# Causal mask of the key-side scores: a select by GpSimd on the exponentials in place of mask products on TensorE

**Profiler page.** One profiled execution on the slowest core, in us unless ns is written; L12 is line 12 of the kernel. 1 busy time (PEld: TensorE's weight loads), 2 busy tenths in 40 slices (PEclk: granted clock), 3 DMA queues, 4 the chain that ended last, 5 costly groups with the idle time before them and its releaser, 6 DMA issues.

```text
span 430.8 us, 6349 instructions; the slowest of 8 cores (428.5 to 430.8 us)
## 1 busy us (share of the span) xinstructions
PE 396.4 (92%) x2415; PEld 256.7 (60%) x2415; DVE 234.5 (54%) x330; ACT 222.3 (52%) x330; POOL 140.0 (33%) x91
## 2 busy tenths in 40 slices
PE   0859989999999999999899899999999999899996
PEld 0648554444444645557677665565567788688885
DVE  3746877847577774353483887663515345332121
ACT  1522345566547367667236247349865545454541
POOL 4170404704802540750000000003353937544432
PEclk9969699999999999999999999999999999999999
DMA  7275660000000000602406062001310310010001
GB/s 174 122 160 133 147 146 2 0 2 0 2 0 0 2 2 6 144 1 57 92 0 148 2 156 89 2 1 27 99 49 2 97 27 0 2 49 2 1 0 49
DMA packets 12029, 21.42 MB, mean 50 GB/s; under 512 B 2400, under 2 KB 2400, under 8 KB 11872
## 3 DMA queue, kind: packets, MB, share of 16 engines
q1 hardware_dynamic: 12000, 21.02, 19.6%
HBM read 7.38 MB, written 1.05 MB: 20 GB/s over the span
## 4 chain that ended last, share of the span: by engine, by line
PE 77%; DVE 10%; ACT 5%; issue 3%; DMA 3%; SPq 1%; ACTq 0%; DVEq 0%
PE ps_slots L831 12%; PE ps_acc L672 10%; PE ps_slots L798 9%; PE ps_slots L617 7%; PE ps_slots L618 7%; PE ps_slots L619 6%; DVE tops L1218 6%; PE ps_acc L686 6%; PE ps_acc L617 3%; PE ps_acc L619 3%; PE ps_acc L618 3%; DMA probs<-mats_dram 2%; ACT probs L1013 2%; PE ps_slots L898 2%; PE ps_slots L749 2%
## 5 line engine op out<-in xcount | busy, mean ns | idle before, releaser
L1218 DVE TENSOR_REDUCE tops<-ps_slots 128x2 bf16<-128x1024 f32 (+2 forms) x112 | 120.5, 1112 | 44.7 <-PE ps_slots L798 32.8
L1013 ACT ACTIVATE probs<-ps_slots 128x1024 f32<-128x1024 f32 (+3 forms) x70 | 62.8, 921 | 36.5 <-PE ps_slots L831 25.7
L798 PE MATMUL ps_slots<-stacks 96*128 96x512 f32 (+2 forms) x224 | 71.2, 413 | 11.2 <-issue 4.8
L831 PE MATMUL ps_slots<-stacks 97*128 97x512 f32 (+3 forms) x224 | 72.3, 406 | 2.3 <-DVE tops L1218 0.8
L608 POOL TENSOR_TENSOR psums<-psums,probs 128x2048 f32<-128x2048 f32 x9 | 41.3, 4592 | 65.2 <-ACT probs L1013 65.0
L798 PEld LDWEIGHTS ps_slots<-stacks 96*128 96x128 f32 x224 | 37.2, 193 | 38.9 <-DVE tops L1218 13.4
L596 POOL TENSOR_TENSOR w_lo<-nat,w_hi 128x512 fp32r<-128x512 f32 x32 | 41.2, 1290 | 54.0 <-ACT w_hi L1099 53.9
L831 PEld LDWEIGHTS ps_slots<-stacks 97*128 97x128 f32 x224 | 38.5, 189 | 32.4 <-issue 15.1
L590 POOL TENSOR_TENSOR stacks<-x_in,stacks 128x512 fp32r<-128x512 f32 x16 | 20.2, 1288 | 108.6 <-ACT stacks L1077 108.6
L1330 DVE SCALAR_TENSOR_TENSOR nat<-ps_slots,nat 128x512 f32<-128x512 f32 x32 | 22.1, 691 | 55.4 <-PE ps_slots L619 45.1
L1099 ACT CAST w_hi<-nat 128x512 fp32r<-128x512 f32 x32 | 19.9, 620 | 45.1 <-DVE nat L1330 45.1
(11 more groups left out here) (156 smaller groups left out, 640.7 us busy)
## 6 DMA issues: line engine op xcount, KB each, us to landing
stacks<-nat SPq DMA_DIRECT2D x96, 128.0 KB, 2.4
x_in<-experts_dram SPq DMA_DIRECT2D x16, 256.0 KB, 2.9
x_in<-x_in_dram SPq DMA_DIRECT2D x4, 256.0 KB, 4.9
probs<-mats_dram SPq DMA_DIRECT2D x2, 512.0 KB, 8.8
probs<-mats_dram SPq DMA_DIRECT2D x1, 1024.0 KB, 10.5
out_dram<-res_norm SPq DMA_DIRECT2D x4, 256.0 KB, 2.1
sel_w<-sel_dram SPq DMA_DIRECT2D x1, 32.0 KB, 8.4
gnw<-norm_dram SPq DMA_DIRECT2D x1, 2.0 KB, 6.9
```

Source lines behind the costliest of these rows:

```text
L798: mm = pe.matmul(acc[:, HALF * e:HALF * e + n_keys], q_st[0:MID, g, j, P * i:P * i + P], k_st[0:MID, g, j, HALF * kh:HALF * kh + n_keys], ...
L831: mm = pe.matmul(at[:, a:HALF], k_st[0:MID + 1, g, j, P * k:P * k + P], q_st[0:MID + 1, g, j, HALF * hf + a:HALF * hf + HALF], start=True, ...
L1013: done(act.activation(tile_of(s)[:, e:e + 2, a:HALF], acc[:, :, a:HALF], ACT.Exp, scale=SCALE), s)
L1218: done(dve.reduce_max(tops[:, kh, 2 * pr:2 * pr + 2, i], acc[:, :, 0:cols(st, i, kh)], AX_X), s)
```

**Old kernel.**

- time, median of 3 runs: 432.63 us (432.15 to 433.49)
- profiled execution: 432.57 us, span of its slowest core 430.8 us
- spans of the 8 cores: 428.5 to 430.8 us, mean granted clock 0.984 to 0.988
- TensorE busy: 396.4 us (92%)
- VectorE busy: 234.5 us (54%)
- ScalarE busy: 222.3 us (52%)
- GpSimd busy: 140.0 us (33%)
- chain that ended last: TensorE 77%, VectorE 10%, ScalarE 5%, issue 3%, DMA 3%

**Computes.**

```python
def reference(x, ...):                       # x: (8, 256, 32, 32)
    # stage 0: group norm, 8-head attention without a mask over T = 1024 positions, residual
    xn = group_norm(xf, norm_w, norm_b)
    qkv = einsum('oc,bct->bot', qkv_w, xn) + qkv_b
    weight = softmax(einsum('bct,bcs->bts', q * scale, k * scale))
    a = einsum('bts,bcs->bct', weight, v)
    x = xf + einsum('oc,bct->bot', proj_w, a) + proj_b
    # stage 1: layer norm, causal 8-head attention over the same positions, residual
    K, Q, V = (_ln_t(t) @ W + b for each)
    scores = where(causal, Q K^T / sqrt(32), -inf)
    t = t + (softmax(scores) V) @ W_O + b_O
    # experts: layer norm, 32 experts of width 64, the best 2 of each token by a sigmoid gate
    h = relu(einsum('td,edh->teh', xt, keys))
    t = t + einsum('teh,te,ehv->tv', h, w, values)
```

**Change tried.** The key-side mask matrix and its products go. In their place GpSimd sets the exponentials above the diagonal to zero, in the 128 x 2 x 128 corner of each crossed tile of stage 1, once after the "mix" and once after the "mixb" exponential; TensorE waits for the second of the two before it consumes the tile. The rows of ones in the stacked keys, so far two memsets of GpSimd after the splits, are two copies of ScalarE at the start. The second part of the weights (matrices 2 and 3) stands after the first projection. ORDER is a new one. It has 20 warm-up products in four places (10, 3, 4, 3) where the old one has 21 (10, 4, 6, 1).

```diff
--- before.py
+++ after.py
@@ -30,14 +30,14 @@
 
 
 ORDER = (
-    "q5 w10 q5 t1 q1 t1 q1 t1 q1 t2 q1 t2 q3 t1 q1 t1 q2 t5 q2 t1 r1 t3 m1 w4 t1 q1 r1 w6 m1 t1 m1 t3 m2 t2 m2 t1 "
-    "m1 t1 m1 t1 m1 r1 t1 m1 t3 m1 t1 m1 t3 m2 t1 m1 r1 n1 m1 t1 m2 t1 l1 m3 t1 m1 t3 m1 t1 m1 t1 m2 r1 t1 m2 t3 "
-    "m1 t1 m1 t4 m1 r1 t3 l1 m1 n1 m1 t2 l1 m2 t1 m1 l1 m2 t1 m1 t2 m1 l1 t1 l1 r1 t1 m1 l1 t1 m1 l1 t1 m1 t1 m1 "
-    "t2 m1 t2 m1 l1 m1 l2 m1 r1 n1 q1 m1 q1 m2 l1 m3 q1 m3 t3 q1 m3 t1 m2 t4 l1 r1 m1 r1 n1 m1 q2 l1 q1 m1 q1 l1 "
-    "m2 l3 t1 l1 t2 m1 l1 t1 m1 l1 t2 l1 r1 t2 q4 m1 r1 m1 n1 q1 m3 t7 l1 t1 q1 t1 m1 t1 m1 q1 t1 m1 t2 m1 t1 r1 "
-    "t3 m1 q1 l1 m1 t2 p1 r1 n1 t2 m1 t2 l1 m2 t1 l1 m3 t1 l1 t3 m1 t1 m1 l1 t1 m1 l1 t1 m1 t2 l1 t1 m1 r1 t1 m2 "
-    "t1 l1 r1 m3 n1 m1 l1 p1 m2 p3 m2 p1 l2 m4 l2 p2 m4 l1 x1 m1 x1 m1 x1 n1 l1 x2 l1 x3 l1 p4 l1 x2 p1 x1 w1 l1 "
-    "x2 l1 x2 l1 x1 p1 x2 p2 l1 p1 x4 l1 x5 l2 x39 "
+    "q4 w10 q11 t3 q1 t2 q1 t1 q1 t3 w3 t3 q3 t2 q1 r1 q1 t4 m1 t1 r1 w4 m2 t1 m2 t1 m1 t1 m1 t3 m2 t2 m1 t1 m2 "
+    "t1 m1 t2 m1 r1 t1 m1 t3 m1 t1 m1 t2 r1 t1 n1 m1 t2 l1 m2 t1 m3 t1 m1 t2 m2 r1 t1 m1 t2 m1 t1 m1 t3 m2 t1 l1 "
+    "m1 t1 r1 t3 n1 m1 t1 m1 t1 l1 m3 t1 l1 m1 t1 m1 l1 t2 m2 t1 l1 t1 m1 l1 r1 m1 t1 l1 t1 m1 t1 m1 t2 m1 l1 m1 "
+    "t2 m1 l2 r1 n1 m1 q1 m1 q1 m1 l1 m7 q1 t4 m2 t2 m1 q1 m1 r1 m2 l1 t1 m1 t1 n1 r1 q1 l1 m1 q3 l1 m2 l4 t3 m1 "
+    "l1 t1 m1 l1 t2 l1 m1 r1 t2 q2 r1 q2 m1 n1 m3 q1 t6 m1 p1 t3 q1 m1 t1 l1 r1 q1 t3 q1 t2 l1 m2 t3 m1 t1 m1 r1 "
+    "n1 t3 m2 t1 m1 l1 m1 t1 m1 l1 t1 m3 l2 t3 m1 l1 t1 m1 t2 l1 t1 m2 t1 r1 t3 m1 l1 r1 m4 n1 p2 l1 m2 p2 m1 l2 "
+    "m1 p2 m4 l3 m2 x1 m2 x1 m2 p1 x1 n1 l1 x3 l1 x3 p1 x1 p1 l1 p1 l1 x1 l1 x1 p2 l1 x3 l1 p1 x3 p1 x1 l1 p2 x3 "
+    "l1 x5 w3 l2 x39 "
 )
 
 
@@ -100,8 +100,8 @@
     def projections(self):
 
         v = lambda st, *tiles: [("v", st, n) for n in tiles]
-        out = [("stats",), ("weights", 0), ("gn",), ("split", 0), ("split", 1)] + self.qk(0, 0, 0)
-        out += self.qk(0, 0, 1) + [("weights", 1)] + v(0, 0, 1, 2, 3) + self.qk(0, 1, 0) + [("weights", 2)] + self.qk(0, 1, 1)
+        out = [("stats",), ("weights", 0), ("gn",), ("split", 0), ("split", 1)] + self.qk(0, 0, 0)[:1]
+        out += [("weights", 1)] + self.qk(0, 0, 0)[1:] + self.qk(0, 0, 1) + v(0, 0, 1, 2, 3) + self.qk(0, 1, 0) + [("weights", 2)] + self.qk(0, 1, 1)
         out += self.qk(1, 0, 0) + self.qk(1, 1, 0) + v(1, 0, 1) + self.qk(1, 0, 1) + v(1, 2, 3) + self.qk(1, 1, 1)
         return out
 
@@ -153,7 +153,12 @@
     return s[4] in ADDED.get((s[1], s[3]), ())
 
 
-N_CONSTS = 20
+def crossed(s):
+
+    return s[1] == 1 and s[4] // 4 == s[3]
+
+
+N_CONSTS = 18
 SLOTS = 3
 
 SINGLE = ("gn", "qk", "v", "out", "lna", "lnm", "lnb", "lnr", "logits", "turn", "up")
@@ -185,6 +190,8 @@
             use(s)
         if kind == "mixb" and added_up(s) and s[4] != min(ADDED[s[1], s[3]]):
             add("add", s)
+        if kind in ("mix", "mixb") and crossed(s):
+            add("clip", s)
         if kind in ("norm", "down"):
             add("acc", s)
         if kind == "down":
@@ -285,7 +292,6 @@
         spread = sb("spread", [P, 2, P], F32R)
         minus_bf = sb("minus_bf", [P, P], BF16)
         mask_qk_r = sb("mask_qk_r", [P, P], F32R)
-        mask_kq_r = sb("mask_kq_r", [P, P], F32R)
         mean_w = sb("mean_w", [P, HD])
         block_w = sb("block_w", [P, P])
         ones32 = sb("ones32", [P, HD])
@@ -320,7 +326,7 @@
         gate_parts = sb("gate_parts", [P, PH + 1, 2, E], F32R)
         w_turn = sb("w_turn", [P, NH, HALF], F32R)
 
-        ident, mask_qk, mask_kq = (xn[:, 0, P * n:P * n + P] for n in range(3))
+        ident, mask_qk = (xn[:, 0, P * n:P * n + P] for n in range(2))
 
         xt = squares
         rtmp = squares[:, 0, :]
@@ -339,6 +345,7 @@
         passed = sem("passed")
         consts = sem("consts")
         fills = sem("fills")
+        ones_in = sem("ones_in")
         params_in = sem("params_in")
         weights_in = [sem(f"weights_in{n}") for n in range(len(WEIGHT_PARTS))]
         weights_hi = sem("weights_hi")
@@ -372,6 +379,7 @@
         row_ready = sem("row_ready")
         mixed = sem("mixed")
         tile_added = sem("tile_added")
+        clipped = sem("clipped")
         acc_read = sem("acc_read")
         out_read = sem("out_read")
         att_ready = sem("att_ready")
@@ -520,22 +528,19 @@
             pool.memset(pick[:], 0.0).then_inc(consts, 1)
             pool.memset(minus_bf[:], 0.0).then_inc(consts, 1)
             pool.memset(mask_qk, 0.0).then_inc(consts, 1)
-            pool.memset(mask_kq, 0.0).then_inc(consts, 1)
             pool.memset(block_w[:], 1.0 / NORM_GROUP).then_inc(consts, 1)
             pool.memset(mean_w[:], 1.0 / C).then_inc(consts, 1)
             pool.memset(ones32[:], 1.0).then_inc(consts, 1)
             pool.memset(quarter_w[:], 1.0 / HD).then_inc(consts, 1)
             pool.memset(f(gate_parts[:, PH, :, :]), 0.0).then_inc(consts, 1)
 
-            pool.wait_ge(consts, 10)
+            pool.wait_ge(consts, 9)
             for m, value in ((ident, 1.0), (minus_bf[:], -1.0)):
                 pool.affine_select(out=m, in_=m, compare_op=ALU.not_equal, fill=value, base=0,
                                    pattern=[[-1, P]], channel_multiplier=1).then_inc(consts, 1)
 
             pool.affine_select(out=mask_qk, in_=mask_qk, compare_op=ALU.is_ge, fill=MASKED, base=0,
                                pattern=[[-1, P]], channel_multiplier=1).then_inc(consts, 1)
-            pool.affine_select(out=mask_kq, in_=mask_kq, compare_op=ALU.is_ge, fill=MASKED, base=0,
-                               pattern=[[1, P]], channel_multiplier=-1).then_inc(consts, 1)
             pool.affine_select(out=pick[:], in_=pick[:], compare_op=ALU.not_equal, fill=1.0, base=0,
                                pattern=[[-1, E]], channel_multiplier=1).then_inc(consts, 1)
             blocks = block_w[:].rearrange("p (n e) -> p n e", e=NORM_GROUP)
@@ -545,7 +550,7 @@
             pool.affine_select(out=quarter_w[:], in_=quarter_w[:], compare_op=ALU.is_ge, fill=0.0, base=0,
                                pattern=[[-HD, PH], [0, P]], channel_multiplier=1).then_inc(consts, 1)
 
-            pool.wait_ge(consts, 17)
+            pool.wait_ge(consts, 15)
             pool.affine_select(out=pick[:], in_=pick[:], compare_op=ALU.not_equal, fill=1.0, base=-E,
                                pattern=[[-1, E]], channel_multiplier=1).then_inc(consts, 1)
             pool.affine_select(out=quarter_w[:], in_=quarter_w[:], compare_op=ALU.is_ge, fill=0.0, base=HD - 1,
@@ -558,14 +563,8 @@
                 b, n = slot_of(u)
                 pool.wait_ge(slot_read[b], n)
 
-            pool.wait_ge(acts_lo, 2)
-            for g in range(CT):
-                if g > 0:
-                    pool.wait_ge(fills, g)
-                pool.memset(f(k_st[MID:MID + 1, g, :, :]), 1.0).then_inc(fills, 1)
-            pool.wait_ge(fills, CT)
             pool.memset(pad_sel[:], -1.0).then_inc(fills, 1)
-            pool.wait_ge(fills, CT + 1)
+            pool.wait_ge(fills, 1)
 
             for s in steps:
                 if s[0] == "weights" and s[1] > 0:
@@ -589,6 +588,14 @@
                     pool.wait_ge(part_hi, j + 1)
                     pool.tensor_tensor(expert_part(1, j), expert_sb[:, j % RING, :], f(expert_part(0, j)),
                                        ALU.subtract).then_inc(part_lo, 1)
+                if s[0] in ("mix", "mixb") and crossed(s):
+                    kind, st, g, hf, k = s
+                    a = first(st, hf, k)
+                    e = 0 if kind == "mix" else 2
+                    read(s)
+                    corner = tile_of(s)[:, e:e + 2, a:a + P]
+                    pool.affine_select(out=corner, in_=corner, compare_op=ALU.is_ge, fill=0.0, base=0,
+                                       pattern=[[0, 2], [1, P]], channel_multiplier=-1).then_inc(clipped, 1)
                 if s[0] == "up":
                     u = no["up"][s] - 1
 
@@ -632,7 +639,7 @@
 
             waited = set()
             pe.wait_ge(consts, N_CONSTS)
-            pe.wait_ge(rounded, 3)
+            pe.wait_ge(rounded, 2)
 
             def bank(u):
 
@@ -655,8 +662,11 @@
                 _, st, g, hf, k = s
                 a = first(st, hf, k)
 
-                read(s)
-                read(("mixb",) + s[1:])
+                if crossed(s):
+                    pe.wait_ge(clipped, no["clip"][("mixb",) + s[1:]])
+                else:
+                    read(s)
+                    read(("mixb",) + s[1:])
                 if k == 0:
                     if g == 0:
 
@@ -820,19 +830,16 @@
                     _, st, g, hf, k = s
                     if k == 0:
 
-                        pe.wait_ge(fills, g + 1)
+                        pe.wait_ge(ones_in, g + 1)
                         pe.wait_ge(row_ready, no["row"][("row", st, g, 0 if kind == "mix" else 1, hf)])
                     a = first(st, hf, k)
```

(12 more changed lines are left out.)

**After the run.** New time over old: 0.9689, so faster.

The kernel after takes 420.03 us against 433.43 us for the kernel before in the same series: a ratio of 0.9689, with a 95% interval of 0.9666 to 0.9712, so 3.1% faster. The ratios in this document leave out executions in the chip's slower state, in which four cores show a lower granted clock and the time is some per cent longer (one of the ten here, 465.53 us), so they can differ a little from the quotient of two medians. Its profiled execution has a span of 420.1 us on the slowest core.

A forecast was written before the change was run, and what follows sets the result against it. The prediction took the kernel to be bound by TensorE, busy 396 of 430.8 us, where the change acts. It summed 432.6 - 6 (masks) - 3 (gap) - 1 (clock) + 1.5 (selects) = 424 us, range 418 to 430 us.

The forecast's parts named there:

- terms for the mask: 64 mask products removed from TensorE's path save about 6 us; 32 selects on GpSimd give back 1.5 us.
- The start: Second weights and three value projections fill TensorE's 4.8 us gap before the first score product: 3 us gained.
- 1 us on the clock: A fuller TensorE at the start may bring its granted clock, 0.77 between 20 and 30 us, back sooner: 1 us.
- The mask products: Each costs TensorE at most 0.13 us, less at narrow tiles; at 0.10 us the 64 cost about 6 us.
- The selects: 32 on GpSimd between exponential and value product, perhaps 0.4 us per 256 columns; some TensorE waits, 1.5 us given back.
- strongest way to a slower kernel: 16 diagonal tiles each stall TensorE about 1 us at select and GpSimd queue, start gains nothing: 436 us; slower 0.06.
- The ones by ScalarE: ScalarE's two copies of 4,096 elements take about 7.5 us, ending at 9.6 us, just before TensorE starts at 10.4 us.

**Why the prediction held, and which of its steps missed.**

The prediction was 424 us with a range of 418 to 430; measured were 420.03 us, 3.1% under the kernel before. The direction and the range held, the range in part by luck. The sum left out the largest piece of the gain, 6.6 us from the rest of the new order, and its terms for the mask (6 us less 1.5 us) came to about 2 us too much; together they left the time 2 us above the low end of the range.

**The main cause is the new order of the steps, with the start that it needs.** With the new order, the ones by ScalarE and the second weights moved up, but the old mask products, the kernel took 423.03 us, a ratio of 0.9742. With the selects alone, in the old order, it took 436.14 us, a ratio of 1.0036. So the order and the start bring 2.6% of the 3.1%. The mask brings the rest, about half a per cent, and only in the new order; this share is the less certain one, as the 95% intervals of the two ratios (0.9695 to 0.9790 with the mask products, 0.9666 to 0.9712 for the kernel after) overlap.

**The start: right in kind, and about right in size.** The prediction put 3 us on filling TensorE's gap of 4.8 us with value projections and 1 us on the clock. The new start alone, with the old order behind it, took 429.66 us against 434.13 us for the kernel before in that series, a ratio of 0.9898, or 4.5 us. The gap is filled (TensorE busy for 9.0 us of the ten after 20 us, where it was for 5.2), and the clock there is 1.00. Filling the same gap with 20 products of no use kept the clock as well in those ten microseconds and gave 0.3%: most of the start's gain came with the useful work moved, not with the clock.

**The rest of the order: a step that was missing.** The sum gave the new order no gain outside the gap. The new order was worth 6.6 us more than the new start alone (429.66 to 423.03 us). On the median core 4.3 us of this stand before the first mean of stage 0 is copied. Three things could be told apart there. First, with only the new start, all 8 cores fell to half the clock somewhere between 37 and 50 us; on one core a mean of 0.56 over 5 us, then 0.76 over 5, is 6.8 us at half the clock. With the whole order five of 8 stayed at 1.00. Second, the new order has three warm-up products fewer up to there, and a product of 512 columns takes 0.23 to 0.25 us start to start. Third, something is left that is neither. It shows against a kernel with the new start and three more warm-up products, in which five cores kept the clock up to there: between the cores that stayed at full clock in that kernel and in the one with the whole new order and the mask products lie 3.8 us, of which the warm-up products can be 1.7 us at most. Which exchange of steps brings the other 2 us was not tried and stays open. The three added warm-up products left the time at 429.81 us: three cores still fell early and the slowest core is the time, and the median core, 1.2 us ahead at the first mean of stage 0, was only 0.1 us ahead at its end.

**The mask products: the unit cost right, the effect on the end too large.** The prediction had 0.10 us for each of the 64 products, about 6 us in all, and counted them whole. Read in the traces with and without them, a mask product costs 0.10 us (four products of 256 columns and their masks take 1.03 us, the four alone 0.64). But leaving out both masks and selects in the new order moved the median core's end by only 2.5 us, from 418.9 to 416.4. On cores at full clock the stretch from the end of stage 0 to the end of the causal attention, with 56 of the 64 products, became 3.1 us shorter (129.73 to 126.63 us): TensorE's idle time in it rose from 4.20 to 6.12 us. On the three cores whose clock fell in it, it took 129.7 to 130.5 us, no less than with the mask products at full clock. An engine at 97% in a stretch is close to being the limit, not the only one. The Trainium skill, in "TensorE: Matmul & The Clock Gate", section "Back-to-back issue gap", says that in a stream of weight loads and products the spacing comes from both, and gives about 81 ns for 128 columns. The trace has 0.10 us for each mask product with its change of weights, somewhat above that.

**The selects: no measurable cost here, dear in the old order.** The prediction took 0.4 us for one select and gave back 1.5 us. The selects took 0.41 to 0.50 us on average. In the new order they cost nothing that could be measured: 420.63 us without them, 420.03 us with them, and TensorE waits 0.9 us in two places. In the old order the same 32 selects made it wait 4.5 us in four places, 2.22 us of it where two selects stood behind 4.9 us of GpSimd's expert subtractions. And on six of 8 cores the clock then had a mean of 0.66 to 0.80 between 230 and 240 us, where the kernel before had 1.00; that the selects bring this fall is not shown, as the other two cores had the same waits and kept the clock, and single cores of kernels without selects fell there too (to 0.66 and 0.71). The stalls at the select and behind the expert subtractions are the mechanism that the prediction named as its strongest way to a slower kernel. They are real, and it is the order of the steps that removes them. The price of 436 us that the prediction set on them does not follow from its own terms: 16 tiles at 1 us each, less 6 us for the mask products, are 442.6 us before any other wait. That the kernel with the selects alone took 436.14 us, with 4.5 us of such waits and against 434.13 us for the kernel before, is chance. In sum, the new mask is worth between 2 and 3 us in the new order (418.9 to 416.8 us on the median core, 423.03 to 420.03 us in time) and minus 0.4% in the old one.

**The ones by ScalarE: right in size, with less room than it said.** Predicted were about 7.5 us up to 9.6 us, just ahead of TensorE's start at 10.4 us. They took 7.1 us, up to 9.2 us, with the last cast ending at 9.7 us. The 10.4 us hold for the slowest core of the kernel before; on its other seven the first product started at 9.4 to 9.8 us. In the kernel after the profile names that last cast as what the first product waited for on three of 8 cores, where it started at 9.8 us, so by these figures the copies cost a few tenths of a microsecond at most there.

```profile
PE ps_slots L764 <- ACT mask_qk_r L948: 9.8, 1, 9.8
```

Whether the start would gain as much with the ones left on GpSimd was not tried. The trace only shows that they stood there from 20.0 to 27.1 us, where the second weights are now subtracted from 20.6 us.

**What to carry to other kernels.**

Where a change brings a new order of the work with it, cost the order as a change of its own: replace it alone, and the rest alone. Here 2.6% was order and start, and the operation in the change's name was worth 0.4% lost in the old order and about half a per cent gained in the new one (ratios 0.9742 and 0.9689, from two series). Work taken off an engine that is busy for 97% of a stretch does not come back whole; of 6.4 us of mask products 2.5 us reached the end of the median core. When an operation moves to an engine with a fixed program order, read what stands ahead of it in that engine's queue at each place, not only its own duration.

**What the runs showed of the hardware.**

One place in a kernel can sit on the edge of the clock's fall, with cores that run the same program on other data landing on either side. With three more warm-up products at one place the granted clock between 40 and 50 us was 1.00 on five cores and fell on three. Such falls are worth microseconds: in the kernel after, the same stretch of the causal stage took 126.8 us on the core that kept its clock and 128.3 to 130.0 us on the seven that did not. In all these windows the fall is to 0.50 of full speed, so 1.2 in place of 2.4 GHz, and mean values such as 0.56 or 0.81 are mixtures of the two. The Trainium skill, in "TensorE: Matmul & The Clock Gate", section "The HAM clock gate", names 1.2 and 2.4 GHz as the two states that one will see. The one-microsecond windows of the kernel with the new start alone (core 7) agree (busy time of TensorE second, granted clock third from the end):

```profile
36.00:37.00 1.00, 0.59 (x3) 1.00 0.94 213
37.00:38.00 1.00, 0.91 (x3) 1.00 0.88 205
38.00:39.00 1.00, 0.67 (x3) 1.00 0.89 205
39.00:40.00 1.00, 0.60 (x3) 1.00 0.77 178
40.00:41.00 1.00, 0.60 (x2) 0.60 0.92 209
41.00:42.00 1.00, 1.00 (x3) 0.50 0.86 201
...
46.00:47.00 1.00, 1.00 (x4) 0.50 0.79 182
47.00:48.00 1.00, 1.00 (x6) 0.98 0.01 2
```

TensorE had no long wait ahead of this fall, only several short ones: it was busy for 0.59 to 0.91 us of each microsecond from 36 to 40 us. The waits there were for VectorE's maxima, the longest of them 0.4 us.
